# Gathers of a recommender tower, divided into stretches that pause while a tile's products are made

### What does this kernel compute?

```python
e = jnp.stack([tbl_0[ids[:, 0]], ..., tbl_26[ids[:, 26]]], axis=1)      # 2048 x 27 x 128
dot = jnp.einsum('bnd,bmd->bnm', e, e)
z = dot.reshape(2048, 27 * 27)[:, idx]                                  # the 351 pairs i < j
h = jnp.concatenate([z, dense_ctx], axis=1)
h = jnp.maximum(h @ W_top1 + b_top1, 0.0)                               # 512
h = jnp.maximum(h @ W_top2 + b_top2, 0.0)                               # 256
y = h @ W_top3                                                          # 1
```

### What was edited?

`PAUSE` names four gathers of each supertile, numbered 0 to 67 within it and on into the next: 44, 55, 66 and 76. Before gather `68 n + PAUSE[t]`, GpSimd waits until the products of tile (n, t) are complete. In turn TensorE, ahead of the first half of the products of that tile, waits until the gather just before that pause has landed. In the last supertile the fourth of these pauses lies beyond the last gather, and its wait on TensorE is left out. The helper `gather` turns a gather's number into its buffer and semaphore count.

```diff
+PAUSE = [44, 55, 66, 76]
...
+        def gather(g):
+            k, f = g // NC, g % NC
+            part = f // (TG * BACK)
+            return k, f, part, 16 * (PART_ROWS[part] * (k // ST) + f - TG * BACK * part + 1)
...
+        PAUSES = {NC * ST * n + PAUSE[t]: ST * n + t + 1 for n in range(NS) for t in range(ST)}
...
                 for f in range(NC):
+                    if (NC * k + f) in PAUSES:
+                        pool.wait_ge(dot_done[1], PAUSES[NC * k + f])
                     pool.indirect_dma_start(
...
-            def products(n, t, q):
+            def products(n, t, q, final):
                 if q == 0:
                     for pair in range(2):
                         pe.wait_ge(tr_read[pair], banks_through(n, t, pair))
                         pe.wait_ge(hot_read[pair], hot_uses(n + 1, pair))
+                    before = gather(PAUSE[t] - 1)
+                    if not (final and before[0] >= ST):
+                        k, f, part, count = before
+                        pe.wait_ge(rows_ready[k % ST][part], count + 16 * PART_ROWS[part] * n)
...
-                    products(n, t, 0)
+                    products(n, t, 0, final)
...
-                    products(n, t, 1)
+                    products(n, t, 1, final)
```

### Where does the old version spend its time?

The page is one execution under the profiler, slowest core; times in us unless marked ns, Lnnn a source line. Parts: engine busy times, 40 slices in busy tenths (PEclk is TensorE's granted clock), DMA queues, the critical chain, the costliest instruction groups (busy, mean ns, idle before and its releaser), DMA issues. The chain is left out here.

```text
span 415.4 us, 13736 instructions
## 1 busy us (share of the span) xinstructions
PE 343.4 (83%) x5744; PEld 294.0 (71%) x5744; DVE 200.2 (48%) x422; ACT 115.1 (28%) x190; POOL 279.3 (67%) x280
## 2 busy tenths in 40 slices
PE   0798887676899997897499998896999998888728
PEld 0566666566777887887388888785887887788626
DVE  1799972111389952121289972211389962121100
ACT  1545322102232332232122232331223322231202
POOL 5778877777777777777777777777777777710000
PEclk9999998889899999999979999998999999998978
DMA  8999612776377312777665322676578212654230
GB/s 212 241 238 225 180 44 65 152 150 133 98 157 172 74 51 59 161 137 144 126 148 141 93 52 54 130 153 135 123 143 183 77 47 60 134 88 83 46 57 1
DMA packets 107358, 49.50 MB, mean 119 GB/s; under 512 B 89682, under 2 KB 96210, under 8 KB 107300
## 3 DMA queue, kind: packets, MB, share of 16 engines
q1 hardware_dynamic: 95696, 29.44, 34.1%
q0 software_dynamic: 8704, 17.84, 16.8%
q10 hardware_dynamic: 2900, 1.35, 1.4%
HBM read 38.11 MB, written 10.49 MB: 117 GB/s over the span
## 5 line engine op out<-in xcount | busy, mean ns | idle before, releaser
L328 POOL DMA_INDIRECT rows<-in_tbl,cold_ids x272 | 278.4, 1024 | 85.7 <-issue 82.6
L350 DVE TENSOR_SCALAR onehot<-hot_ids,row_number 125x512 fp32r<-125x512 int32 x336 | 148.6, 489 | 14.1 <-PE ps_hot L489 13.8
L487 PE MATMUL ps_hot<-onehot,table_hi 125*128 125x512 f32 x336 | 135.4, 403 | 23.8 <-DVE onehot L350 18.9
L489 PE MATMUL ps_hot<-onehot,table_lo 125*128 125x512 f32 x336 | 133.7, 398 | 0.0
L487 PEld LDWEIGHTS ps_hot<-onehot,table_hi 125*128 125x128 f32 x336 | 65.0, 193 | 42.3 <-issue 19.7
L511 PE MATMUL ps_dot<-eT 128*27 128x27 f32 x4096 | 61.7, 194 | 24.6 <-issue 17.5
L426 ACT COPY eT<-ps_hot 128x512 f32<-128x512 f32 x40 | 45.9, 1147 | 117.0 <-PE ps_hot L489 117.0
L511 PEld LDWEIGHTS ps_dot<-eT 128*27 128x27 f32 x4096 | 50.3, 104 | 35.5 <-issue 28.2
L489 PEld LDWEIGHTS ps_hot<-onehot,table_lo 125*128 125x128 f32 x336 | 65.0, 193 | 13.2
L363 DVE COPY eT<-ps_tr 128x512 f32<-128x512 f32 (+1 forms) x40 | 25.2, 630 | 101.5 <-PE ps_tr L499 101.5
L523 PE MATMUL ps_h<-zT,w 128*128 128x128 f32 x360 | 53.7, 292 | 4.1 <-issue 3.6
(11 more groups left out here) (31 smaller groups left out, 58.4 us busy)
## 6 DMA issues: line engine op xcount, KB each, us to landing
hot_ids<-in_hot_ids SPq DMA_DIRECT2D x40, 256.0 KB
dots_scratch<-dots SPq DMA_DIRECT2D x62, 160.0 KB
rows<-in_tbl,cold_ids POOLq DMA_INDIRECT x272, 2.9
zT<-dots_scratch SPq DMA_DIRECT2D x48, 58.5 KB
dots<-in_tbl SPq DMA_DIRECT2D x3, 448.0 KB
dots<-in_tbl SPq DMA_DIRECT2D x2, 560.0 KB
w<-in_tbl SPq DMA_DIRECT2D x2, 448.0 KB
w<-in_w SPq DMA_DIRECT2D x1, 512.0 KB, 10.0
```

The costliest lines, as they stand in the source:

```text
L328: pool.indirect_dma_start(out=rows[t][:, f, :], out_offset=None, in_=x["cold"][f][:, :], in_offset=bass.IndirectOffsetOnAxis(ap=cold_ids[: ...
L350: dve.tensor_scalar(onehot[:, c % NO, :], hot_ids[h % NI][0:CR, :], row, None, ALU.is_equal).then_inc(onehot_ready, 1)
L487: pe.matmul(ps_hot[h % 2][:, :], table_hi[:, c, :], onehot[:, c % NO, :], start=(c == FROM[h]), stop=False)
L489: pe.matmul(ps_hot[h % 2][:, :], table_lo[:, c, :], onehot[:, c % NO, :], start=False, stop=(c == FROM[h + 1] - 1)).then_inc(onehot_used, 1)
```

### How fast was the old version?

| | before |
|---|---|
| median of 3 runs, us | 419.19 |
| profiled execution, us | 417.17 |
| its span, us | 415.4 |
| mean granted TensorE clock | 0.959 |
| TensorE matmul (PE) busy, us | 343.4 (83%) |
| VectorE (DVE) busy, us | 200.2 (48%) |
| ScalarE (ACT) busy, us | 115.1 (28%) |
| GpSimd (POOL) busy, us | 279.3 (67%) |
| last gather issued at, us of the span | 364.8 |

### What happened to the run time?

Change in run time: +23.1%.

The kernel with the change takes 514.05 us (median of 10 runs, 510.72 to 517.12) where the kernel before, beside it, takes 417.76 us: a ratio of 1.2309, 95% interval 1.2258 to 1.2359. It is 96 us slower. The profiled execution's span went from 415.4 to 510.6 us, by 95.2 us.

The account below looks back on a forecast made before the run. The prediction took TensorE to set the pace before the change, and its coupling with GpSimd's gathers to lengthen turns afterwards. Adding +25, +37 and +14 us, it summed 419 + 76 = 495 us, range 462 to 522 us.

Parts of the forecast that it names:

- mechanism: Between GpSimd and TensorE: products wait for a numbered gather, the next gather waits for the products; slower, chance 0.91.
- No lead can be saved up: Between two tiles' products lie 11, 11 and 10 gathers, not less, so GpSimd cannot get ahead; +6.9, +6.9, +5.7 us.
- The eleven gathers between two tiles' products: Among the tiles: 10 x 1.21 us plus 2.9 us of landing, 15.0 us, where TensorE had 6.9 us of other work.
- The first term that was too small: One tile's products on TensorE: about 4.2 us, part of their idle time gone, giving turns of 19.2 or 18.0 us.
- The second term that was too small: In the lookups: 36 gathers take about 48 us, just hidden by lookups and next transposes of about 50 us.
- the first supertile: Three longer turns, about 19 us, plus gather 44 coming late, roughly 8 us: +25 us, an estimate.
- the turns of the two middle ones: Tile turns in the two full middle supertiles, lengthened from 12.3 us to 19.2 or 18.0 us: +37 us.
- those of the last: Tile turns in the last supertile, whose fourth tile has no wait for a gather: +14 us.
- the three stretches of lookups: Between supertiles: about 48 us of gathers just hidden behind about 50 us of lookups and transposes, so no added time.
- the 8 us of the first products: In the first supertile gather 44 comes late, roughly 8 us more than its products need before the change.
- the 12.3 us of the one that it took: TensorE's turn before the change, from one tile's first product to the next tile's, 170.85 to 183.14 us: 12.3 us.
- The strongest way to a faster kernel: Inside the products 24.6 us of idle time goes and gathers crowd closer, no wait felt: 395 us; faster, chance 0.06.

### Why was the prediction right, and where its sum was short?

The forecast was 495 us, slower, in a range of 462 to 522 us; 514 us were measured. Its mechanism held, and two of its terms were too small.

**The main cause: the two waits tie two loops that ran side by side into one ring.** Before the change GpSimd issued its gathers without ever waiting for the products, and TensorE waited for a gather only once, for 3.4 us. With both waits, gathers and products of a supertile come one after the other. In GpSimd's timeline a round of the ring, from the first gather behind the second supertile's first products (197.31 us) to the same place one supertile on (314.04 us), takes 116.7 us: 86.7 us of issuing 68 gathers and four pauses of 6.53 + 9.29 + 6.45 + 7.71 = 30.0 us.

```profile
197.31 0.94 POOL L342 DMA_INDIRECT rows<-in_tbl,cold_ids  x1 [6.72 <-PE ps_dot L529]
...
314.04 0.94 POOL L342 DMA_INDIRECT rows<-in_tbl,cold_ids  x1 [7.71 <-PE ps_dot L529]
```

TensorE's round between the same products had been 254.06 - 158.37 = 95.7 us before the change, and in the next supertile 92.1 us.

```profile
158.37 1.80 PE L511 MATMUL ps_dot<-eT 128*27 128x27 f32 x127
...
254.06 1.82 PE L511 MATMUL ps_dot<-eT 128*27 128x27 f32 x128
```

The ring is longer, so it sets the time. That the pair is the cause was measured: with GpSimd's pauses alone the kernel took 420.2 us, with TensorE's waits alone (at gathers close by that complete a part of a buffer) 428.3 us, with both 514 us.

**"No lead can be saved up" held.** The pauses are at fixed gathers, so GpSimd's head start is the same in every supertile, however fast it is. With a single pause per supertile, which made GpSimd's rounds 95.5, 96.4 and 94.5 us, the kernel took 430.0 us. That fits a threshold and not a price for each pause: up to the length of TensorE's round a pause is nearly free, beyond it each one counts in full. Numbers of pauses between one and four were not run.

**The eleven gathers between two tiles' products held.** Forecast were 15.0 us for ten issues of 1.21 us and one landing; the gap between products measured 15.5 us, and 14.2 us with ten gathers. Moving gathers from these stretches to the lookups is no way out: with 4 gathers between tiles the kernel took 532.7 us, since TensorE then waited up to 28.7 us ahead of a supertile's first products.

**The first term that was too small: the products' length.** The forecast took 4.2 us for a tile's products, on the assumption that part of their idle time would go. In the second supertile they took 4.71, 4.57, 7.23 and 4.49 us. Two things stand behind this, and both are in the traces.

The first is idle time inside the products. What is put down to "issue" there went only from 17.5 to 16.2 us, though no gathers ran. The trace of the DMA queues shows what it is. After the change the products hold 18 such gaps, of 0.4 to 2.0 us, and each of the 18 ends 1.2 to 1.6 us after a transfer of 16 KB of instructions has landed. TensorE waits there for its next instructions, not for gathers, so these gaps could not go with the gathers. The 7.23 us hold two of them; the page's row of the instruction queue (packets, MB, share of 16 DMA engines) stands first:

```profile
q8 instruction: 48, 0.79, 0.6%
...
235.68 0.80 PE L574 MATMUL ps_h<-h,w 128*1 128x128 f32 x3 [1.55 <-issue]
...
239.41 0.30 PE L529 MATMUL ps_dot<-eT 128*27 128x27 f32 x4 [1.23 <-issue]
```

The second is the clock. The products now start after TensorE has idled 3 to 9 us, at a lower granted clock (0.50 to 0.64 in this supertile). Windows over a tile's products, with the third layer's four matmuls between them: length, busy us of PE, PEld, DVE, ACT and POOL, granted clock, DMA share, GB/s. First the kernel before, with gathers running:

```profile
158.37:162.82 4.45, 3.56 (x261) 3.04 (x261) 0.89 (x2) 1.37 (x4) 3.26 (x4) 1.00 0.21 55
170.85:176.30 5.45, 4.33 (x261) 3.56 (x261) 0.89 (x2) 1.37 (x4) 4.23 (x5) 1.00 0.61 146
```

Then after the change, without gathers, behind a wait of TensorE:

```profile
212.33:216.90 4.57, 4.13 (x260) 3.72 (x261) 0.89 (x2) 0.26 (x1) 0.00 (x0) 0.53 0.01 4
232.41:239.64 7.23, 4.45 (x261) 3.89 (x261) 0.89 (x2) 0.25 (x1) 0.00 (x0) 0.50 0.02 5
```

And after the change, in the one tile whose wait for gathers was not felt:

```profile
310.02:313.75 3.73, 3.01 (x262) 2.80 (x262) 0.89 (x2) 1.36 (x4) 0.00 (x0) 1.00 0.03 9
```

Products without gathers beside them are quicker at the full clock: 3.01 us busy against 3.56 and 4.33. The kernel before shows the same once its last gather has been issued: the products of its last two tiles are busy 3.26 and 3.00 us. The clock takes it back: at a granted 0.50 to 0.53, which is the level of 1.2 GHz, they are busy 4.13 and 4.45 us. With GpSimd's pauses alone, where TensorE does not idle first, a quiet half of the products shows the quick pace, 1.27 us for 128 matmuls, where the kernel before took 1.87 us beside its gathers:

```profile
258.83 1.27 PE L525 MATMUL ps_dot<-eT 128*27 128x27 f32 x128
```

This is the small gain that the pause can bring, half a microsecond for a half of a tile's products. It shows in single tiles only; over the whole that kernel was not faster.

**The second term that was too small: the lookups.** The forecast had 48 us of gathers hidden behind about 50 us of TensorE's work. In two of three places it was not hidden: TensorE waited 3.24 us and 4.34 us for the gather ahead of the next supertile's first products. The kernel before spent 46.0, 52.1 and 45.7 us from one supertile's last products to the next one's first; the forecast had looked at the middle one. That one alone holds a gap of 4.68 us, at the place where TensorE's loop over the two middle supertiles jumps back to its start; after the change a gap of 4.91 us stands there, and this is the one place where the gathers stayed hidden.

**The sum.** From the starts of the products in both timelines, the first supertile lost 29.8 us (forecast: 25), the turns of the two middle ones 43.4 (37), those of the last 14.6 (14), the three stretches of lookups 6.9 together (0), the tail 0.5. That is 95.2 us for 76.

The forecast's own steps add up to more than it wrote: turns of +6.9, +6.9 and +5.7 us in two supertiles make 39 us and not 37, and with the 8 us of the first products the first supertile makes 27.5 us and not 25, so 499 us in place of 495. Some of its closeness is luck: in the two middle supertiles the turns after the change were 10.0 us longer than forecast, but the turns before had been 5.6 us longer than the 12.3 us of the one that it took, and that made good more than half.

**The strongest way to a faster kernel did not come.** It supposed that the products' 24.6 us of idle time would go and the gathers crowd closer. The gaps that wait for instructions stayed, and a gather kept its 0.94 us and 0.30 us.

### What carries over to other kernels?

Before two engines are made to wait for each other at fixed points, add up the ring that this makes: all the work of one between its pauses, the latency of handing over, and the work of the other during the pauses. If the sum exceeds the round of the engine that sets the pace, the difference is paid in every round, wherever the points are put; one direction of waiting, or fewer meetings than the slack allows, can be nearly free. When a stretch of TensorE work is to be estimated from one turn, look at the others first, and price work that comes behind a wait at the clock that TensorE has after idling.

### What did the runs show of the hardware?

A tile's products depend on what runs beside them and on the clock by about as much: per half of 128 matmuls 1.27 us quiet at the full clock, 1.71 to 1.87 us quiet at about half of it, 1.74 to 2.30 us with gathers at the full clock. Why gathers slow them was not tried.

The gaps of 0.4 to 2.0 us inside the products come without gathers too, and after the change they lie in the same place of the loop in both middle supertiles (the third tile: 1.55 and 1.23 us, then 1.60 and 1.23 us). They are waits for instructions: each of the 18 ends 1.2 to 1.6 us after 16 KB of instructions have landed. Counted in TensorE's instructions, the first nine (75.71 to 257.52 us) lie 512, 512, 768, 1024, 768, 512, 256 and 512 apart, and the last nine (312.51 to 483.80 us) 768, 512, 256, 512, 1024, 512, 768 and 512, always a multiple of 256; the loop's jump lies between the nines. The Trainium skill, "Runtime: NRT & Kernel Launch", section "Instruction fetch mechanics", says that TensorE's instructions arrive in blocks of 256 and that crossing into a new block is mostly hidden. The trace agrees with the 256. Inside the products the crossings are often not hidden: 4096 matmuls and 4096 weight loads make some 32 blocks, an estimate, and the 18 gaps sum to 19.4 us. In the run with 4 gathers between tiles, where TensorE hardly idles ahead of most products, the gaps grow to as much as 3.1 us.

GpSimd's gathers slow down while VectorE makes the one-hot matrices: after the change 158 of the 272 run beside no instruction of that kind and take 0.94 us in the mean, and 91 run wholly beside such instructions and take 1.10 us. TensorE's lookups run at the same time, and no run separates the two. GpSimd's timeline after the change, first in the tiles, then in the lookups:

```profile
247.46 0.94 POOL L342 DMA_INDIRECT rows<-in_tbl,cold_ids  x1 [0.30 <-issue]
...
285.21 1.05 POOL L342 DMA_INDIRECT rows<-in_tbl,cold_ids  x1 [0.31 <-issue]
```

The Trainium skill, "DMA: Bandwidth & Descriptors", section "SWDGE vs HWDGE vs iDMA", says that GpSimd writes the descriptors of its DMAs into on-chip memory and that VectorE can lock it out of there in some of its modes. The 0.94 and 1.05 us agree in direction; which mode VectorE was in no row here shows.
